# Expert feed-forward halves: routing and layer norm of other blocks in single steps per tile, and constant matmuls of TensorE ahead of attention

**Trace summary.** How to read it: one execution, slowest core, us unless ns; L and a number is a source line. 1 busy time by engine, 2 the same in 40 slices (tenths; PEclk the granted TensorE clock), 3 DMA queues, 4 the chain that set the end, 5 groups by cost and what they waited for, 6 DMA issues and landing times.

```text
span 1837.0 us, 25263 instructions
## 1 busy us (share of the span) xinstructions
PE 1629.1 (89%) x6840; PEld 1203.0 (65%) x6840; DVE 1271.7 (69%) x2156; ACT 1018.7 (55%) x2065; POOL 987.9 (54%) x955
## 2 busy tenths in 40 slices
PE   8997477788899887999799888998998879999998
PEld 6775233333477665788689556886886657878887
DVE  5565799999655748766578477665774586656666
ACT  4433644444333355566477555663776546656665
POOL 1101076676300056788343566883344558878887
PEclk9998799999899989999899999997999899999999
DMA  2000000000000064575200245662000446656664
GB/s 99 10 0 1 0 1 1 0 0 0 7 1 1 1 169 117 139 179 135 56 1 1 52 110 131 176 167 64 1 1 27 104 110 172 170 139 174 173 173 111
DMA packets 57659, 136.51 MB, mean 74 GB/s; under 512 B 10251, under 2 KB 33251, under 8 KB 57187
## 3 DMA queue, kind: packets, MB, share of 16 engines
q1 hardware_dynamic: 57571, 135.47, 28.6%
HBM read 133.33 MB, written 2.10 MB: 74 GB/s over the span
## 4 chain that ended last, share of the span: by engine, by line
PE 60%; DVE 8%; ACT 3%; issue 3%; POOL 2%; POOLq 1%; DMA 0%; ACTq 0%; DVEq 0%; SPq 0%
PE ps L226 18%; PE ps L227 16%; PE ps L228 16%; DVE ps L1283 2%; PE ps L1480 2%; PE ps L1465 1%; DVE e_h L1288 1%; PE ps L1466 1%; PE ps L1467 1%; PE ps L766 1%; POOL m_hc L976 1%; POOL e_lo L234 1%; ACT L240 1%; PE ps L367 1%; POOLq L215 1%
## 5 line engine op out<-in xcount | busy, mean ns | idle before, releaser
L234 POOL TENSOR_TENSOR e_lo<-e_h,e_hi 128x512 fp32r<-128x512 f32 (+1 forms) x368 | 476.0, 1293 | 206.3 <-ACT e_hi L231 196.9
L1283 DVE TENSOR_TENSOR ps<-e_s,ps 128x512 f32<-128x512 f32 x352 | 244.9, 696 | 220.0 <-PE ps L228 157.8
L1129 ACT ACTIVATE e_s<-ps 128x512 f32<-128x512 f32 (+1 forms) x368 | 220.0, 598 | 281.0 <-PE ps L228 280.7
L226 PE MATMUL ps<-xn_hi,eh 128*128 128x512 f32 x704 | 292.1, 415 | 58.0 <-DVE ps L1283 39.5
L227 PE MATMUL ps<-xn_lo,eh 128*128 128x512 f32 x704 | 284.1, 404 | 0.0
L228 PE MATMUL ps<-xn_hi,el 128*128 128x512 f32 x704 | 283.0, 402 | 0.0
L1288 DVE TENSOR_TENSOR e_h<-ps,rwb 128x512 f32<-128x512 f32 x352 | 243.2, 691 | 20.6 <-DVE ps L1283 7.0
L231 ACT ACTIVATE e_hi<-e_h 128x512 fp32r<-128x512 f32 (+1 forms) x368 | 229.6, 624 | 45.9 <-DVE e_h L1288 45.9
L976 POOL TENSOR_TENSOR m_hc<-m_h,m_c 128x512 f32<-128x512 f32 x128 | 172.1, 1345 | 125.0 <-DVE m_h L932 121.9
L234 POOL TENSOR_TENSOR el<-e_raw,eh 128x128 fp32r<-128x128 f32 (+1 forms) x352 | 217.3, 617 | 30.3 <-ACT eh L1118 30.3
L226 PEld LDWEIGHTS ps<-xn_hi,eh 128*128 128x128 f32 x704 | 135.1, 192 | 110.6 <-DVE ps L1283 58.3
(11 more groups left out here) (232 smaller groups left out, 3284.6 us busy)
## 6 DMA issues: line engine op xcount, KB each, us to landing
e_raw<-in_experts SPq DMA_DIRECT2D x176, 192.0 KB, 3.9
rwb<-rw_rows SPq DMA_DIRECT2D x64, 352.0 KB
rwb<-rw_rows SPq DMA_DIRECT2D x80, 256.0 KB
rwb<-rw_rows SPq DMA_DIRECT2D x32, 320.0 KB
rwb<-rw_rows SPq DMA_DIRECT2D x48, 192.0 KB
rwb<-rw_rows SPq DMA_DIRECT2D x32, 224.0 KB
rwb<-rw_rows SPq DMA_DIRECT2D x32, 160.0 KB
rwb<-rw_rows SPq DMA_DIRECT2D x80, 64.0 KB
```

The source lines that it names most:

```text
L226: pe.matmul(out, w_hi, x_hi, start=start, stop=False, skip_group_check=True)
L234: return eng.tensor_tensor(lo, full, hi.bitcast(F32), ALU.subtract)
L1129: act.activation(e_s[0:rows_, buf, :], ps[0:rows_, 4, :], ACT.Silu).then_inc(S["silu"], 1)
L1283: dve.tensor_tensor(ps[:, bank, :], e_s[:, buf, :], ps[:, 5, :], ALU.mult).then_inc(S["gated"], 1)
```

**Old kernel.**

- median of 3 runs: 1844.18 us (1843.59 to 1848.32)
- the profiled execution: 1839.23 us, span 1837.0 us
- TensorE matmul busy: 1629.1 us, 89%
- VectorE busy: 1271.7 us, 69%
- ScalarE busy: 1018.7 us, 55%
- GpSimd busy: 987.9 us, 54%
- mean granted TensorE clock: 0.955 of full speed
- TensorE's share of the chain that ended last: 60%

**Reference program.**

```python
def _route(x, gate_w, gate_bias):
    T = x.shape[0]
    logits = x @ gate_w.T
    scores = jax.nn.sigmoid(logits)
    scores_for_choice = scores + gate_bias[None, :]
    grp = scores_for_choice.reshape(T, NG, E // NG)
    group_scores = jnp.sum(jax.lax.top_k(grp, 2)[0], axis=-1)
    _, gidx = jax.lax.top_k(group_scores, TOPK_GROUP)
    gmask = jnp.zeros((T, NG), dtype=scores.dtype).at[jnp.arange(T)[:, None], gidx].set(1.0)
    emask = jnp.repeat(gmask, E // NG, axis=1)
    masked = jnp.where(emask > 0, scores_for_choice, 0.0)
    _, topk_idx = jax.lax.top_k(masked, TOP_K)
    topk_w = jnp.take_along_axis(scores, topk_idx, axis=1)
    topk_w = topk_w / (jnp.sum(topk_w, axis=-1, keepdims=True) + 1e-20)
    topk_w = topk_w * ROUTED_SCALE
    rw = jnp.zeros((T, E), dtype=scores.dtype).at[jnp.arange(T)[:, None], topk_idx].add(topk_w)
    return rw

def _mlp(x, gw, uw, dw):
    return jax.nn.silu(x @ gw.T) * (x @ uw.T) @ dw.T
...
rw = _route(x, gate_w, gate_bias)          # E = 64 experts, I = 88, top 8 of 4 of 8 groups
expert_out = jax.vmap(lambda gw_, uw_, dw_: _mlp(x, gw_, uw_, dw_))(Wg, Wu, Wd)
routed = jnp.einsum('eth,te->th', expert_out, rw)
shared = _mlp(x, Sg, Su, Sd)
out = (routed + shared).reshape(B, S, H)
...
x = x + 0.5 * _L1_ffn_ref(_layernorm(x, axis=-1), ...)
x = x + _L1_attn_ref(_layernorm(x, axis=-1), ...)
x = x + 0.5 * _L1_ffn_ref(_layernorm(x, axis=-1), ...)
```

**Modification.** The routing steps become a function of their number, and `beside` calls one of the 24 behind each tile: the first block's behind tiles 28 to 51, the second's behind tiles 55 to 78. The steps of the layer norm, the logits, the transposes and the splitting of the attention weights are set further apart in the same way, all rounds but the last of these three halves are unrolled, and the routing weights are stored at the end of the half rather than after chunk 24. In the feed-forward layer ahead of E1A the steps are regrouped (1 to 10, then 11 to 24). Ahead of attention TensorE multiplies the constant `mean_w` with itself 4, 6 and 14 times, around the variance and the spread of the layer norm. The outputs of these matmuls are not read. Loops are unrolled on the four engines alike; TensorE's is shown. The work of the reference is unchanged.

```diff
@@ -233,6 +233,11 @@
         def split_lo(eng, lo, full, hi):
             return eng.tensor_tensor(lo, full, hi.bitcast(F32), ALU.subtract)
 
+        def spin(pe, bank, n):
+
+            for _ in range(n):
+                pe.matmul(ps[:, bank, 0:P], mean_w[:, :], mean_w[:, :], start=True, stop=True, skip_group_check=True)
+
         loads = []
 
         def load_table(act, function):
@@ -451,71 +456,75 @@
-        def route_step(dve, R, b, k, ins):
-
-            ins.then_inc(R["route"], 1)
-            dve.wait_ge(*R("route", ROUTE_STEPS * b + k))
-
-        def route_pairs(dve, R, b):
-
-            dve.wait_ge(*R("scores", b + 1))
...
-        def route_top(dve, R, b):
-
-            for t in range(4):
-                found = dve.max(r_k[2][:, t * 8:t * 8 + 8], r_c[:, t, :])
-            route_step(dve, R, b, 18, found)
-            for t in range(4):
-                found = dve.match_replace(r_t3[:, t, :], r_k[2][:, t * 8:t * 8 + 8], r_c[:, t, :], GONE)
-            route_step(dve, R, b, 19, found)
...
+        def route_find(dve, b, k):
+
+            one = [v.unsqueeze(2) for v in r_k]
+            total = r_k[3][:, 0:4]
+            if k == 1:
+                bias = rows[:, R_GB:R_GB + E].unsqueeze(1).broadcast_to([P, 4, E])
+                return dve.tensor_tensor(r_c[:, :, :], r_s[:, b, :, :], bias, ALU.add)
+            if k == 2:
+                return dve.tensor_tensor(of_groups(r_t, 0, 4), r_c8[:, :, 0:4], r_c8[:, :, 4:8], ALU.max)
+            if k == 3:
+                return dve.tensor_tensor(of_groups(r_u, 0, 4), r_c8[:, :, 0:4], r_c8[:, :, 4:8], ALU.min)
...
+            if k == 18:
+                for t in range(4):
+                    found = dve.max(r_k[2][:, t * 8:t * 8 + 8], r_c[:, t, :])
+                return found
+            if k == 19:
+                for t in range(4):
+                    found = dve.match_replace(r_t3[:, t, :], r_k[2][:, t * 8:t * 8 + 8], r_c[:, t, :], GONE)
+                return found
+            if k == 20:
+                return dve.scalar_tensor_tensor(r_u3, r_t3, GONE, r_s[:, b, :, :], ALU.is_equal, ALU.mult)
+            if k == 21:
+                return dve.tensor_reduce(total, r_u3, AX, ALU.add)
+            if k == 22:
+                return dve.scalar_tensor_tensor(total, total, 1e-20, total, ALU.add, ALU.max)
+            if k == 23:
+                return dve.reciprocal(total, total)
+            return dve.scalar_tensor_tensor(r_t3, r_u3, 2.5, total.unsqueeze(2).broadcast_to([P, 4, E]), ALU.mult, ALU.mult)
+
+        def route_step(dve, R, b, k):
+
+            if k == 1:
+                dve.wait_ge(*R("scores", b + 1))
+            if k == 2 and b:
+            dve.wait_ge(*R("route", ROUTE_STEPS * b + k - 1))
+            route_find(dve, b, k).then_inc(R["route"], 1)
@@ -650,6 +659,9 @@
                         one_centre(dve, N, i - 1)
                 if S is F1 and i == 0:
                     last_weights_low(dve)
+                if R and i >= 2:
+                    for k in range(1, 11):
+                        route_step(dve, R, i - 2, k)
                 if i:
                     one_diagonal(dve, N, i - 1)
                     one_normalise(dve, N, i - 1)
@@ -658,12 +670,8 @@
                         dve.wait_ge(*S("gelu", 8 * i + 4 * (layer_ - 1) + o + 1))
                         split(i, layer_, o)
                     if R and i >= 2 and layer_ == 1:
-                        route_pairs(dve, R, i - 2)
-                        route_groups(dve, R, i - 2)
-                        route_mask(dve, R, i - 2)
-                    if R and i >= 2 and layer_ == 2:
-                        route_top(dve, R, i - 2)
-                        route_weights(dve, R, i - 2)
+                        for k in range(11, ROUTE_STEPS + 1):
+                            route_step(dve, R, i - 2, k)
                 dve.wait_ge(*S("out", i + 1))
                 dve.scalar_tensor_tensor(x[:, cut(i)], ps[:, 3, :], w3_half[:, :], x[:, cut(i)], ALU.mult, ALU.add).then_inc(S["x_new"], 1)
 
@@ -1031,28 +1038,28 @@
 
                 if first is None:
                     return
-                if L and t == 1 and first in L[1]:
+                if t == 1 and first in L[1]:
                     one_mean(pe, L[0], first, 2)
-                if L and t == 2:
+                if t == 2:
                     one_mean(pe, L[0], second, 3)
-                if L and t == 5 and first in L[1]:
+                if t == 6 and first in L[1]:
                     one_var(pe, L[0], first, 2)
-                if L and t == 6:
+                if t == 8:
                     one_var(pe, L[0], second, 3)
-                if L and t == 9 and first in L[1]:
+                if t == 13 and first in L[1]:
                     one_spread(pe, L[0], first, 2)
-                if L and t == 10:
+                if t == 15:
                     one_spread(pe, L[0], second, 3)
-                if t == 14 and first in L[1]:
+                if t == 21 and first in L[1]:
                     pe.wait_ge(*L[0]("normed", first + 1))
                     route_logits(pe, R, L[0], first, 2)
-                if t == 15:
+                if t == 23:
                     pe.wait_ge(*L[0]("normed", second + 1))
                     route_logits(pe, R, L[0], second, 3)
-                if t == 24:
+                if t == 53:
                     pe.wait_ge(*R("scores", first + 1))
                     route_turn(pe, R, first, 2)
-                if t == 34:
+                if t == 80:
                     pe.wait_ge(*R("scores", second + 1))
                     route_turn(pe, R, second, 3)
 
@@ -1074,11 +1081,12 @@
                     if isinstance(i, int):
                         beside(in_round(i, j))
 
-            begun = SIDE if ahead else 0
-            for i in range(begun):
-                round_(i)
-            with pe.Fori(begun, ROUNDS - 1) as i:
-                round_(i)
+            if ahead:
+                for i in range(ROUNDS - 1):
+                    round_(i)
+            else:
+                with pe.Fori(0, ROUNDS - 1) as i:
+                    round_(i)
             for j in range(PER):
                 if j + AHEAD < PER:
                     expert_gate_up(ROUNDS - 1, j + AHEAD, CLOSING)
@@ -1088,8 +1096,11 @@
                     pe.wait_ge(*R("rwt", second + 1))
                     one_mean(pe, N, 2 * half, 2)
             if N:
+                spin(pe, 3, 4)
                 one_var(pe, N, 2 * half, 2)
+                spin(pe, 3, 6)
                 one_spread(pe, N, 2 * half, 3)
+                spin(pe, 2, 14)
 
         def moe_act(act, R):
             act.wait_ge(*R("small_in", 32))
@@ -1139,28 +1150,28 @@
                     return
                 if t == 4 and first in L[1]:
                     one_square(act, L[0], first)
-                if t == 5:
+                if t == 6:
                     one_square(act, L[0], second)
-                if t == 7:
+                if t == 10:
                     if first in L[1]:
                         one_deviation(act, L[0], first, 2)
                     one_deviation(act, L[0], second, 3)
                     load_table(act, ACT.Silu)
-                if t == 12 and first in L[1]:
+                if t == 18 and first in L[1]:
                     one_high(act, L[0], first)
-                if t == 13:
+                if t == 20:
                     one_high(act, L[0], second)
-                if t == 16:
+                if t == 26:
                     if first in L[1]:
                         route_scores(act, R, first, 2)
                     route_scores(act, R, second, 3)
                     load_table(act, ACT.Silu)
-                if t == 26:
+                if t == 55:
                     route_rows(act, R, first, 2)
-                if t == 35:
+                if t == 82:
                     route_rows(act, R, second, 3)
-                if R is R1 and 17 <= t < 17 + ATT_PARTS:
-                    attention_high(act, t - 17)
+                if R is R1 and 58 <= t < 58 + ATT_PARTS:
+                    attention_high(act, t - 58)
 
             gate_up_high(0, 0)
             silu(0, 0, I)
@@ -1292,28 +1305,22 @@
                     return
                 if t == 3 and first in L[1]:
                     one_centre(dve, L[0], first, 2)
-                if t == 4:
+                if t == 5:
                     one_centre(dve, L[0], second, 3)
-                if t == 8 and first in L[1]:
+                if t == 12 and first in L[1]:
                     one_diagonal(dve, L[0], first)
-                if t == 9:
+                if t == 14:
                     one_diagonal(dve, L[0], second)
-                if t == 11 and first in L[1]:
+                if t == 16 and first in L[1]:
                     one_normalise(dve, L[0], first, 2)
-                if t == 12:
+                if t == 18:
                     one_normalise(dve, L[0], second, 3)
```

(99 more changed lines are left out.)

**Outcome.** Run time went down by 4.4%.

| | before | after |
|---|---|---|
| median | 1843.88 us (4 runs, 1843.52 to 1848.32) | 1763.21 us (4 runs, 1760.58 to 1764.6) |
| ratio | | 0.9556, 95% interval 0.9537 to 0.9574 |
| span of the profiled execution | 1837.0 us | 1758.8 us |
| mean granted clock | 0.955 | 0.974 |

A forecast was written before the change was run, and what follows sets the result against it. TensorE was taken to set the time of every expert half. Savings of 27 (routing), 3 (layer norm) and 10 us (constant matmuls) summed to 40 us; the forecast was 1806 us, range 1780 to 1832 us.

The forecast's parts named there:

- the unrolled rounds and the later store of the weights: Unrolled loop rounds and late store of the routing weights: claimed to cost nothing on the path.
- the price of a single step: Routing step behind each of 48 tiles: 0.15 to 0.2 us per tile, 7 to 10 us per half.
- The cost of the batches: Routing steps in batches beside the expert tiles: TensorE loses about 17 us per half, in three halves.
- the layer norm steps: Layer norm steps spread equally over the expert halves: may save 1 us per half, 3 in all.
- The constant matmuls: Ahead of two attentions: filling TensorE's waits raises its clock, saving 5 us each, 10 in all.
- The rival, TensorE's clock as the main price of the batches: From a follow-up's expectations: filling waits ahead of batch-delayed products gives below 1785 us if clock dominates; no chance given.

**Why the prediction was wrong in size.**

**The direction was right and the time was not.** The forecast was 1806 us (1780 to 1832), the measured time 1763.2 us against 1843.9 before. Three parts make the gain up: undoing each alone in the changed kernel cost 53.3 us (routing steps of VectorE in batches again), 20.2 us (layer norm, logits and scores at their old tiles) and 7.0 us (no constant matmuls ahead of attention), together 80.5 of the 80.7 us. That the sum closes so well is in part luck: the last is not clear of noise, and in the profiled executions the first two lengthen the halves by 53.7 and 19.8 us, where the change had shortened them by 70.5. But it leaves little for the unrolled rounds and the later store of the weights, which no run undid alone; the fourth half keeps its loop and takes the same 16.8 us for eight tiles. The forecast had 27, 3 and 10 us for the three. (These add up to 40 us and so to 1804 us, not the 1806 stated.)

**The main cause is that VectorE no longer runs 2 to 6 routing steps in a row between two products that TensorE waits for.** In an undisturbed tile of 2.1 us VectorE works for 1.4 us (two operations of 0.69 us), so some 0.7 us are free in every tile. A batch takes far more: in the kernel with batches back, TensorE stood ten times in the second half for VectorE's product, 15.2 us in all against 0.7 us with single steps, in a half that was 19.7 us longer (222.7 against 203.0 us). Up to 1.2 us of it per half is a wait inside a batch, of VectorE for TensorE's transposes (1.18 us there, 1.25 us in the kernel before); a single step comes late enough not to wait. In the changed kernel TensorE was busy for all 60 us of a stretch with single steps, and did 260 matmuls, against 186 before and 259 undisturbed. The work did not shrink: VectorE's routing operations in the second half, by their durations in the timeline, add up to 25.6 us before, 28.5 us after and 28.3 us with the batches back.

**The step that failed first: the price of a single step.** The prediction gave each of 48 steps 0.15 to 0.2 us, 7 to 10 us per half, because a VectorE operation beside a GpSimd split lasts longer, and so counted a gain of 9 us per half where 17.8 were measured. The steps do last longer, but it costs next to nothing: eight tiles with steps take 16.7 to 17.2 us, eight without 16.8. (In the first half, where a split of the attention's weights follows every second of the steps behind tiles 60 to 74, up to 18.5 us.) One cycle of the changed kernel (timeline, VectorE and GpSimd):

```profile
1093.78 1.30 POOL L234 TENSOR_TENSOR e_lo<-e_h,e_hi 128x512 fp32r<-128x512 f32 x1
1094.02 0.69 DVE L1301 TENSOR_TENSOR e_h<-ps,rwb 128x512 f32<-128x512 f32 x1
1094.63 0.51 DVE L487 TENSOR_TENSOR r_small<-r_small 128x32 f32<-128x32 f32 x1
1095.04 0.46 POOL L234 TENSOR_TENSOR el<-e_raw,eh 128x128 fp32r<-128x128 f32 x1
1095.37 0.70 DVE L1296 TENSOR_TENSOR ps<-e_s,ps 128x512 f32<-128x512 f32 x1 [0.24 <-PE ps L228]
```

The step of 0.19 us takes 0.51 us, since GpSimd's split runs to 1095.08; it still ends at 1095.14, and then VectorE itself waits 0.24 us for TensorE. The row that the price was taken from was a split of 0.45 us that had lasted 0.95 us with a weight load 0.26 us late behind it, between batches. With single steps each step meets GpSimd at nearly the same place, near the end of a split, and lasts some 0.3 us longer than alone (0.51 against 0.19, 0.72 against 0.42). The right bound was there to be computed: 0.7 us free per tile, against 0.2 to 0.8 us for a step. The Trainium skill says on the page "SBUF — State Buffer", section "SBUF: two separate sides", that VectorE and GpSimd take a shared port pair as an exclusive lock for a whole instruction, VectorE only with two SBUF inputs (against a GpSimd instruction that reads SBUF) or in its two-port mode. The trace agrees on which steps stretch: those with two SBUF inputs last to the end of the split or just past it, and the `TENSOR_REDUCE` steps with one took 0.41 us each in the three halves, GpSimd busy or not. But only 0.06 us of the step above lie behind the split's end, less than its 0.19 us alone, so that it stood wholly still until then is not shown.

**Where the free time ends** was shown by two steps behind a tile instead of one: 20.9 us lost, up to 3.5 of them in the wait for the transposes. Two small steps still fit; a pair in which the second step is caught by a split that begins in between (0.41 us became 1.50 us) stands TensorE for 1.29 us.

**The cost of the batches, given as 17 us per half, was right in size:** putting them back cost 53.3 us in three halves, 17.8 us on average. That it fits within 1 us is in part luck. It was read from 60 us of the second half, whose own figure is 19.7 us, and that window begins behind tile 17, the longest of the disturbed tiles (8.0 us), which also bears the scores.

**The second step that failed: the layer norm steps, sized too small.** Given 1 us per half, they and the logits and scores moved with them are worth 6.7. In the second half 4.2 us of it are the layer norm's and 2.0 those of the logits and scores, which the forecast did not name. With all of them back at their old tiles TensorE waited 7.6 us in the first 24 tiles of a half, against 3.3 us in the first 32 of the changed kernel. The prediction's sum held no row for this term, while the stretch of tiles 8 to 15 took 23.3 to 27.3 us before where 16.8 is clean: 6.5 to 10.5 us stood to be read there.

**The constant matmuls** were given 10 us; without them the median is 7.0 us longer, with a spread of 15 us between four runs, so this term is neither confirmed nor refuted. (Its working was loose: 16.6 us of busy time at 0.56 make 9.3 us at the full level, not 8.) The granted clock over the second attention's first 20 us was 0.52 without them and 0.91 with them. The attentions gain little of that: in the profiled executions without and with them the stretch of the first took 148.7 and 149.4 us and that of the second 152.7 and 148.2. With the clock nearly whole, TensorE is busy 15.4 of those 20 us.

**The rival, TensorE's clock as the main price of the batches, fell.** The same 620 matmuls of the second half's first 64 tiles kept TensorE busy for 147.9 us with the batches and 142.7 us without, at 0.98 and 1.00: 5.3 of the 19.7 us, against 14.5 us of waits for VectorE. With constant matmuls ahead of each delayed wait the granted clock over the batches was 1.00 instead of 0.94, and the kernel took 1829.8 us, 13.3 us more than the batches without them. Three of the first block's four long tiles lasted as long at the full clock. The constant matmuls took 2.39 us at each place, too much for the short batches, so how much of the 5.3 us a full clock would give back is left open (one tile went from 5.0 to 4.2 us).

**What to carry to other kernels.**

Where a side job shares an in-order engine with the path, find the free time of that engine in one undisturbed tile and set the job's pieces below it, one per tile; here a piece that fitted cost next to nothing though it ran longer than alone, and two that didn't fit held the path. Look too at what a batch waits for inside itself: here it was another engine's read of the buffer that it overwrites. Price the job by what the tiles around it take over the clean tile, for every stretch of the half, not for the worst one alone. A wait inferred from a disturbed stretch says little about the same pair of engines once the pieces stand apart.

**What the hardware showed that was not expected.**

VectorE's routing steps waited for GpSimd in nearly the same place every time: five of six instances of each of the smallest steps took 0.48 to 0.51 us, where 0.19 us is their shortest, and seven of GpSimd's splits of 0.74 us in the second half's routing tiles took 0.92 to 0.94 us. Of the 24 steps of a block 19 read two tensors of SBUF, and all but one of the 38 in the second half took longer than alone; the tile stayed at 2.1 us. The kernel without the constant matmuls ahead of attention varied by 15 us between its four runs, the one with them by 4 us; why is open.
